# Two changes to a four-layer graph attention kernel: a separate input buffer, and score products with the row tile stationary

## The edit

It has two parts. The input of the next pair gets a buffer of its own, xin; the residual sums of both blocks go to xs, from which the output is stored, and x is loaded at the first block's residual sum instead of behind the second's. In the explicit scores, the operands change places: h's row tile is stationary and M moves, in two groups for each row tile that are 256 and 384 columns wide, with the host's transposition of two weights changed to fit. The widths per row tile were 256, 256, 384, 512 (UL) and 512, 384, 256, 256 (UR); they become 256, 256, 384, 384 (UA) and 384, 384, 256, 256 (UB).

```diff
@@ jobs_of
-            return [("V", b, l, 0)] + [(k, b, l, t) for t in range(NT) for k in ("UL", "UR")]
+            return [("V", b, l, 0)] + [(k, b, l, t) for t in range(NT) for k in ("UA", "UB")]
@@
+    def group_width(kind, t):
+        first = [2, 2, 3, 3][t]
+        return (first if kind == "UA" else NT + 1 - first) * P
+
+    def group_of(m, kind, t, c):
+        both = m.rearrange("p (side c) s -> p side c s", side=2)
+        if (kind, t) == ("UA", 0) or (kind, t) == ("UB", NT - 1):
+            return both[:, :, c, t * P:(t + 1) * P]
+        if kind == "UA":
+            return both[:, 0, c, 0:group_width(kind, t)]
+        return both[:, 1, c, S - group_width(kind, t):S]
@@ buffers
+        xin = [sb(f"xin{b}", [P, NT, D]) for b in range(2)]
         xs = [sb(f"x{b}", [P, NT, D]) for b in range(2)]
@@ SyncE: loads and stores
-                sp.dma_start(xs[b][:, HALVES[h], :], rows[:, HALVES[h], :]).then_inc(x_in[b][h].sem, 16)
+                sp.dma_start(xin[b][:, HALVES[h], :], rows[:, HALVES[h], :]).then_inc(x_in[b][h].sem, 16)
...
+                if s == "R" and l == 1 and not last:
+                    for h, tiles in enumerate(HALVES):
+                        sp.wait_ge(resid_done.sem, resid_done.at(it, (b, l, tiles.stop - 1)))
+                        load_x(b, it + 1, h)
                 if s == "R" and l == LAYERS - 1:
                     rows = out[it * 2 + b].rearrange("(t p) d -> p t d", p=P)
                     for h, tiles in enumerate(HALVES):
                         sp.wait_ge(resid_done.sem, resid_done.at(it, (b, l, tiles.stop - 1)))
-                        sp.dma_start(rows[:, tiles, :], n[:, tiles, :]).then_inc(stored[b].sem, 16)
-                        if not last:
-                            load_x(b, it + 1, h)
+                        sp.dma_start(rows[:, tiles, :], xs[b][:, tiles, :]).then_inc(stored[b].sem, 16)
                     if not last:
                         load_adjt(b, it + 1)
@@ TensorE: explicit scores
-                    if kind in ("UL", "UR"):
-                        side = int(kind == "UR")
-                        if i == 0:
-                            pe.wait_ge(mhi_done.sem, mhi_done.at(it, (b, l, (side + 1) * NC - 1)))
-                            pe.wait_ge(mlo_done.sem, mlo_done.at(it, (b, l, (side + 1) * NC - 1)))
+                    if kind in ("UA", "UB"):
+                        if kind == "UA" and i == 0:
+                            pe.wait_ge(mhi_done.sem, mhi_done.at(it, (b, l, 2 * NC - 1)))
+                            pe.wait_ge(mlo_done.sem, mlo_done.at(it, (b, l, 2 * NC - 1)))
                         cols = slice(i * P, (i + 1) * P)
-                        to = slice(0, max((i + 1) * P, MIN_COLS)) if side == 0 else slice(min(i * P, S - MIN_COLS), S)
                         dst = open_bank(job, it, last)
-                        split_product(dst[:, to], [(mhi[:, side * NC + c, cols], mlo[:, side * NC + c, cols],
-                                                    hthi[b][:, c, to], htlo[b][:, c, to])
-                                                   for c in range(NC)]).then_inc(full[kind].sem, 1)
+                        split_product(dst[:, 0:group_width(kind, i)],
+                                      [(hthi[b][:, c, cols], htlo[b][:, c, cols], group_of(mhi, kind, i, c), group_of(mlo, kind, i, c))
+                                       for c in range(NC)]).then_inc(full[kind].sem, 1)
@@ ScalarE: normalise_x
                     if last is not None:
-                        act.wait_ge(stored[b].sem, stored[b].at(it - b, "o"))
+                        act.wait_ge(resid_done.sem, resid_done.at(it - b, (b, LAYERS - 1, NT - 1)))
+                src = xin[b] if ph == 0 else xs[b]
@@ VectorE: masks on the scores, for each row tile t
-                        if t > 0:
-                            dve.tensor_tensor(e[:, t, 0:lo], source_of("UL", b, l, t)[:, 0:lo], adjt[b][:, t, 0:lo], ALU.mult)
-                        dve.tensor_tensor(lower[:, t, :], source_of("UL", b, l, t)[:, lo:lo + P], upper[:, t, :],
-                                          ALU.mult).then_inc(left_done.sem, 1)
-                        dve.wait_ge(full["UR"].sem, full["UR"].at(it, (b, l, t)))
-                        dve.tensor_tensor(e[:, t, lo:S], source_of("UR", b, l, t)[:, lo:S], adjs[b][:, t, lo:S],
-                                          ALU.mult).then_inc(right_done.sem, 1)
+                        if t == 0:
+                            dve.tensor_tensor(e[:, t, 0:P], ua[:, P:2 * P], adjs[b][:, t, 0:P], ALU.mult)
+                            dve.tensor_tensor(lower[:, t, :], ua[:, 0:P], upper[:, t, :], ALU.mult).then_inc(left_done.sem, 1)
+                            dve.wait_ge(full["UB"].sem, full["UB"].at(it, (b, l, t)))
+                            dve.tensor_tensor(e[:, t, P:S], ub[:, 0:S - P], adjs[b][:, t, P:S], ALU.mult).then_inc(right_done.sem, 1)
+                        elif t < NT - 1:
...
@@ VectorE: residual sums
+                        if l == 1 and t == 0:
+                            dve.wait_ge(stored[b].sem, stored[b].at(it - 1, "o"))
                         dve.wait_ge(affine_done.sem, affine_done.at(it, (b, l, t)))
-                        dst = xs[b] if l == 1 else n
-                        dve.scalar_tensor_tensor(out=dst[:, t, :], in0=n[:, t, :], scalar=0.0, in1=xs[b][:, t, :],
+                        dve.scalar_tensor_tensor(out=xs[b][:, t, :], in0=n[:, t, :], scalar=0.0, in1=(xin if l == 1 else xs)[b][:, t, :],
                                                  op0=ALU.max, op1=ALU.add).then_inc(resid_done.sem, 1)
@@ host
-    nc = _bacc.Bacc("TRN2", target_bir_lowering=False, num_devices=1)
+    nc = _bacc.Bacc("TRN2", target_bir_lowering=False, num_devices=1, dynamic_dma_scratch_size=1024)
...
-        give(name, a.transpose(0, 2, 1) if a.ndim == 3 else a)
+        give(name, a.transpose(0, 2, 1) if a.ndim == 3 and name not in ("L1_gnn_W_left", "L1_gnn_W_right") else a)
```

More of the change, by code:

```diff
@@ L210, in program @@
                           {"T": NC, "U": 1}.get(k, 0))
-                for k in ("T", "U", "M", "V", "HS", "D", "C", "UL", "UR")}
+                for k in ("T", "U", "M", "V", "HS", "D", "C", "UA", "UB")}
         row1_done = signal("row1_done", keys("E", SOFT, 1), 1, 1)
@@ L280, in program @@
         empties = {"T": relu_done, "U": exp_done, "M": mlo_done, "V": biased_done, "HS": hs_done,
-                   "D": dlo_done, "UL": left_done, "UR": right_done}
+                   "D": dlo_done, "UA": left_done, "UB": right_done}
         def w_turn(it, l):
@@ L410, in open_bank @@
                     s = empties[k] if k != "C" else ctx_done if l in SOFT else ectx_done
-                    if not (k == "M" and job[0] in ("UL", "UR")):
+                    if not (k == "M" and job[0] in ("UA", "UB")):
                         pe.wait_ge(s.sem, s.at(it - turn, (b, l, i)))
@@ L589, in normalise_x @@
                     if last is not None:
-                        act.wait_ge(stored[b].sem, stored[b].at(it - b, "o"))
+                        act.wait_ge(resid_done.sem, resid_done.at(it - b, (b, LAYERS - 1, NT - 1)))
+                src = xin[b] if ph == 0 else xs[b]
                 for t in range(NT):
-                    act.activation(n[:, t, :], xs[b][:, t, :], ACT.Identity, bias=xvec["off"][:, b, ph, t:t + 1],
+                    act.activation(n[:, t, :], src[:, t, :], ACT.Identity, bias=xvec["off"][:, b, ph, t:t + 1],
                                    scale=xvec["root"][:, b, ph, t:t + 1]).then_inc(xnorm_done.sem, 1)
@@ L687, in run @@
                     if last and (b, l) == (1, 3):
-                        act.wait_ge(stored[0].sem, stored[0].at(it, "o"))
+                        act.wait_ge(resid_done.sem, resid_done.at(it, (0, 3, NT - 1)))
                     if not soft:
@@ L734, in stats_x @@
                     dve.wait_ge(resid_done.sem, resid_done.at(it, (b, 1, t)))
-                dve.bn_stats(stats[:, t, :], xs[b][:, t, :]).then_inc(xstats_done.sem, 1)
+                dve.bn_stats(stats[:, t, :], (xin if ph == 0 else xs)[b][:, t, :]).then_inc(xstats_done.sem, 1)
             def aggregate_x(b, ph, it):
@@ L837, in run @@
                         lo = t * P
-                        dve.wait_ge(full["UL"].sem, full["UL"].at(it, (b, l, t)))
+                        dve.wait_ge(full["UA"].sem, full["UA"].at(it, (b, l, t)))
                         if t == 0:
                             dve.wait_ge(ahi_done.sem, ahi_done.at(it, (b, l, 0), 1))
-                        if t > 0:
-                            dve.tensor_tensor(e[:, t, 0:lo], source_of("UL", b, l, t)[:, 0:lo], adjt[b][:, t, 0:lo], ALU.mult)
-                        dve.tensor_tensor(lower[:, t, :], source_of("UL", b, l, t)[:, lo:lo + P], upper[:, t, :],
-                                          ALU.mult).then_inc(left_done.sem, 1)
@@ L847, in run @@
-                        dve.wait_ge(full["UR"].sem, full["UR"].at(it, (b, l, t)))
```

(15 more changed lines are left out.)

## What the kernel has to compute

```python
m_left  = einsum('bsh,oh->bso', h, W_left[l])
m_right = einsum('bsh,oh->bso', h, W_right[l])
u_left  = einsum('bih,bjh->bij', h, m_left) / temper
u_right = einsum('bih,bjh->bij', h, m_right) / temper
u = u_left * adj_tri + u_left * diag_mask + u_right * swapaxes(adj_tri, 1, 2)
delta_exp_u = exp(u) * adj
...
x = x + first_block(relu(layernorm(x)), adj, ...)
x = x + second_block(relu(layernorm(x)), adj, ...)
```

## Baseline

| | |
|---|---|
| median of the runs | 2727.66 us |
| the profiled execution | 2726.34 us, span 2724.6 us |
| TensorE matmul busy | 2563.4 us (94%), 14496 matmuls |
| VectorE busy | 1890.5 us (69%), 4324 instructions |
| GpSimd busy | 1485.7 us (55%) |
| ScalarE busy | 1171.8 us (43%) |
| mean granted TensorE clock | 0.983 |
| chain that ended last | TensorE 71%, VectorE 16%, issue 7% |

### Profiler output for the unedited kernel

How to read it: one execution, slowest core, us unless ns; L and a number is a source line. 1 busy time by engine, 2 the same in 40 slices (tenths; PEclk the granted TensorE clock), 3 DMA queues, 4 the chain that set the end, 5 groups by cost and what they waited for, 6 DMA issues and landing times.

```text
span 2724.6 us, 43464 instructions
## 1 busy us (share of the span) xinstructions
PE 2563.4 (94%) x14496; PEld 2413.6 (89%) x14496; DVE 1890.5 (69%) x4324; ACT 1171.8 (43%) x2116; POOL 1485.7 (55%) x1485
## 2 busy tenths in 40 slices
PE   7999989999899998999989999899998999999997
PEld 7989879899898998989989899898998989989896
DVE  4786767857678576785667856678576785677756
ACT  3434444444434443444434444334443344443443
POOL 4565455654456544565545655456554565555645
PEclk9999999999999999999999999999999999999999
DMA  4110121111211012110221101211012110121111
GB/s 152 36 35 21 64 97 36 36 30 59 92 36 36 30 64 88 36 36 30 64 88 36 36 30 64 88 36 36 30 64 88 36 36 30 64 89 33 35 30 33
DMA packets 88579, 139.94 MB, mean 51 GB/s; under 512 B 4848, under 2 KB 71920, under 8 KB 88304
## 3 DMA queue, kind: packets, MB, share of 16 engines
q1 hardware_dynamic: 88304, 136.60, 15.6%
HBM read 124.00 MB, written 12.58 MB: 50 GB/s over the span
## 4 chain that ended last, share of the span: by engine, by line
PE 71%; DVE 16%; issue 7%; ACT 3%; POOL 3%; DVEq 1%; ACTq 0%; POOLq 0%
PE bank L425 67%; PE bank L467 3%; DVE biased L716 2%; DVE n L950 2%; DVE e L816 2%; DVE stats L735 1%; DVE x L955 1%; DVE rmax L749 1%; ACT n L698 1%; DVE n L955 1%; DVE diag_scratch L759 1%; ACT whi L575 1%; POOL linlo L980 1%; PE bank L526 1%; ACT n L592 1%
## 5 line engine op out<-in xcount | busy, mean ns | idle before, releaser
L425 PE MATMUL bank<-whi,hThi 128*128 128x384 f32 x1536 | 523.3, 341 | 28.6 <-DVE biased L716 15.6
L425 PE MATMUL bank<-wlo,hThi 128*128 128x384 f32 x1536 | 517.1, 337 | 0.0
L425 PE MATMUL bank<-whi,hTlo 128*128 128x384 f32 x1536 | 516.8, 336 | 0.0
L980 POOL TENSOR_TENSOR vlo<-biased,vhi 128x384 fp32r<-128x384 f32 x256 | 254.9, 998 | 284.1 <-ACT vhi L580 283.4
L999 POOL TENSOR_TENSOR hTlo<-hTf,hThi 128x512 fp32r<-128x512 f32 x192 | 251.8, 1321 | 195.6 <-DVE hThi L788 195.6
L425 PEld LDWEIGHTS bank<-whi,hThi 128*128 128x128 f32 x1536 | 288.7, 188 | 39.5 <-DVE biased L716 22.4
L425 PEld LDWEIGHTS bank<-wlo,hThi 128*128 128x128 f32 x1536 | 288.8, 188 | 1.3
L425 PEld LDWEIGHTS bank<-whi,hTlo 128*128 128x128 f32 x1536 | 288.4, 188 | 0.0
L425 PE MATMUL bank<-hThi,vhi 128*128 128x256 f32 (+2 forms) x768 | 255.9, 333 | 27.5 <-issue 22.1
L975 POOL TENSOR_TENSOR wlo<-wraw,whi 128x1152 fp32r<-128x1152 f32 x99 | 262.5, 2683 | 8.3 <-ACT whi L575 8.3
L1042 POOL TENSOR_TENSOR e<-e,lower 128x128 f32<-128x128 f32 x128 | 92.4, 722 | 317.1 <-DVE e L848 317.1
(11 more groups left out here) (127 smaller groups left out, 6476.0 us busy)
## 6 DMA issues: line engine op xcount, KB each, us to landing
adjT<-in_adj_t_dram SPq DMA_DIRECT2D x16, 1024.0 KB, 8.0
adj<-in_adj_dram SPq DMA_DIRECT2D x16, 1024.0 KB, 10.3
x<-in_x_dram SPq DMA_DIRECT2D x32, 384.0 KB, 4.7
out_dram<-n SPq DMA_DIRECT2D x32, 384.0 KB, 3.2
wraw<-in_L_gnn_Wl_dram SPq DMA_DIRECT2D x17, 576.0 KB, 5.9
wraw<-in_L_gnn_Wr_dram SPq DMA_DIRECT2D x17, 576.0 KB, 4.7
wraw<-in_L_gnn_Ws_dram SPq DMA_DIRECT2D x17, 576.0 KB, 4.1
wraw<-in_L_gnn_W_left_dram SPq DMA_DIRECT2D x16, 576.0 KB, 4.9
```

Source lines behind the costliest of these rows:

```text
L425: ins = pe.matmul(dst, a, c, start=(k == 0), stop=(k == total - 1))
L980: pool.tensor_tensor(dst, biased[:, biased_done.index[(b, l, i)] % RING, :], hi.bitcast(F32), ALU.subtract).then_inc(vlo_done.sem, 1)
```

## Forecast, written ahead of the run

The prediction took TensorE to bound the kernel where the score products are made. Its terms, 16.8 - 14 + 11, gave about 14 us gained: 2714 us, range 2696 to 2733.

## Timing with the edit

Run time stayed within half a per cent, up by 0.35%.

| | before | after |
|---|---|---|
| median, 14 runs each | 2727.21 us (2725.92 to 2729.62) | 2737.96 us (2732.11 to 2742.62) |
| the profiled execution's span | 2724.6 us | 2737.8 us |
| TensorE matmul busy | 2563.4 us | 2542.8 us |
| mean granted TensorE clock | 0.983 | 0.976 |

The change made the kernel slower: ratio 1.0035, 95% interval 1.0027 to 1.0043. TensorE has 20.6 us less to do and the kernel takes 10.8 us more.

A forecast was written before the change was run, and what follows sets the result against it.

The forecast's parts named there:

- The loads of x, moved away from the loop's turn: At loop's turn: VectorE's 3.25 us stand, if instruction fetch behind the queue, shrinks 1.5 us a turn, about 11 us.
- The two middle score stages: Second and third of a pair's four score stages: low halves ready in time, 16 x 1.05 = 16.8 us gained.
- The first and the fourth stage: Score stages where VectorE's six low halves come late: no gain, about 1 us each lost to clock, 14 us.
- The way to the other side: Every first and fourth stage loses 1.7 us to clock, turn gives nothing: 10 us slower, 2738 us; slower 0.18.

## Looking back

### Why the prediction was wrong

It forecast 2714 us, 14 us faster, and the kernel became 10.8 us slower, 2737.96 us. The main cause of the outcome is the early loading of x. With the buffer part alone the kernel took 2738.91 us against 2728.55; with both parts, and only the loads of x put back between the stores, 2729.57 us. The score part alone took 2728.68 us: its gain was eaten inside the kernel.

VectorE stands (is idle) twice at each turn of the loop: ahead of the bias add of the next pair's first value tile, and then between two small memsets.

- **The loads of x, moved away from the loop's turn, were to give VectorE 1.5 us a turn, about 11 us in all: this is the step that failed, in its sign.** The reading that VectorE stands there behind the loads was right for the second stand: with the adjacency and weight loads held back, it fell from between 3.0 and 5.2 us to 1.6 us a turn, and the kernel took 2723.13 us. What failed was to count bytes. The loads of x had stood in front of the adjacency's in one queue and kept them back. With x gone, the adjacency's first load is issued 0.8 to 1.3 us behind the end of the residual sum instead of 1.9 to 2.4 us (in one turn at 1722.80, with the sum's end at 1721.96; before at 1717.84, with its end at 1715.66), and the second stand grew from 20.2 to 27.7 us over the six turns, though less was left to move. TensorE's waits for VectorE's bias adds grew with it, from 15.6 to 22.6 us. The prediction also took seven turns; the loop goes back six times, since the last pair is peeled off. In place of 11 us gained, 10.4 us were lost.
- **The two middle score stages were to gain 16.8 us: right.** A stage fell from 11.57 to 10.60 us, 15.5 us in sum.
- **The first and the fourth stage were to gain nothing, since their first group now waits for all six low halves of M from VectorE, and to lose about 1 us each to the clock, 14 us in all: right, by about the amount.** They lost 7.9 and 4.8 us over all pairs, 12.7 us in sum. The first group starts 1.8 us later in both. The fourth stage's columns, from the first matmul, took 10.59 us where its clock stayed up (five pairs), so that they were done when the old ones were, 10.69 us behind the last low half of M against 10.73; where the clock fell (three pairs) they took 12.13 us. In the first stage the lower level lasted 32.7 us over the eight pairs against 23.9 before; at half speed that is 4.4 us of the 7.9. The rest fits the rows too: before, part of the slow stretch passed while TensorE worked on the left group, ahead of the last low half (from 1550.3 to 1551.64 in the pair shown), and cost little there. With the first group again taking only left columns, which wait for three low halves, the two stages were 18.7 us shorter than in the changed kernel and the middle ones 7.0 us longer, and the kernel took 2719.39 us.
- **Missed: 4.3 us in the context product behind the fourth stage,** 0.6 us in each of seven pairs. Before and after, it ends 7.12 to 7.14 us behind GpSimd's last low half of a value tile, and that one hangs on VectorE by way of ScalarE. VectorE works from its last mask on the second row tile almost without a wait, and that mask starts 5.63 us behind the last low half of M, where the clock stays up, and before it started 5.14 us behind it (one pair of each below; the low halves end at 1674.96 and 1680.74). Before, the first group was done ahead of the last low half, and 9 x 1152 columns lay between that and the mask; now 9 x 1280 do, and the difference is 0.53 us at 0.456 ns a column. The columns saved in the later row tiles come when VectorE is already behind. With the first group taking left columns only, that mask starts at 5.14 again and the context product ends where it did before, though TensorE is through the scores 0.5 us sooner. So these rows put the end there down to VectorE's chain and not to TensorE; no run took VectorE's work away to test it.

```profile
1680.11 0.56 DVE L848 TENSOR_TENSOR e<-bank,adj 128x384 f32<-128x384 f32 x1 [0.64 <-PE bank L425]
```

```profile
1686.37 0.56 DVE L872 TENSOR_TENSOR e<-bank,adj 128x384 f32<-128x384 f32 x1 [0.76 <-PE bank L443]
```

- **Missed: 5.9 us behind the turn.** Of these, 3.6 lie in the context product that follows TensorE's long stand there: its matmuls run at the lower level for 17.3 us over seven pairs, before for 9.4 us. The other 2.3 are the second graph's value products, 17.58 us in each pair against 17.25. Why was not tried.
- **The way to the other side** was named with 2738 us, from every first and fourth stage losing 1.7 us to the clock and nothing at the turn. The time came out there, the way did not: the score part alone lost 0.1 us, the early loads of x the rest.

On the turn, the Trainium skill, "Runtime: NRT & Kernel Launch", section on instruction fetch mechanics, says that a taken branch to a target outside the two pages held forces a fetch by DMA before execution goes on. The trace agrees as far as it shows it: the stands come only where the loop goes back. Where the kernel after passes from the loop's last turn into the peeled pair, VectorE does not stand (its timeline there):

```profile
2400.86 3.58 DVE L985 SCALAR_TENSOR_TENSOR x<-n,x 128x384 f32<-128x384 f32 x4
2404.36 0.54 DVE L733 TENSOR_TENSOR biased<-bank,bias 128x384 f32<-128x384 f32 x1
2404.86 0.07 DVE L825 MEMSET vhi<- 128x16 f32 x1
...
2404.89 0.07 DVE L826 MEMSET vlo<- 128x16 f32 x1
```

The residual sum, the bias add and the two memsets follow one another at once; at a turn back there are 2 to 3 us ahead of the bias add and 3 to 5 us between the memsets. The memsets are past there before the same loads are issued, from 2405.18 us on, so this passage shows that the stands belong to the way back, and nothing of the loads.

What joins the loads to the second stand is one packet of an instruction queue, 8 KB. From the DMA view of the kernel after, 1724.7 to 1730 us, which holds the second stand, packets, MB and share of the engines by queue:

```profile
q1 hardware_dynamic: 895, 1.79, 99.9%
q14 instruction: 1, 0.01, 0.4%
```

The data queue holds the engines for 99.9% of that stretch. The packet starts at 1727.89, and the stand ends at 1729.69. At all 42 turns of the seven kernels exactly one packet of this queue starts between the start of the bias add and the end of the second stand, and the stand ends 1.76 to 1.85 us behind its start in 38 of them and at most 2.25 us in the others. With the adjacency and weight loads held back the packet starts 0.3 to 0.5 us behind the start of the bias add, with those loads in the queue 1.4 to 4.2 us. On average over the six turns that is 2.2 to 2.4 us in the three kernels that load x at the turn, and 3.4, 3.5 and 2.6 us in the changed kernel, the buffer part alone and the kernel with left columns first. So the second stand is as long as this packet is late, and it is late behind the data. That it holds VectorE's instructions, and that the adjacency's earlier place is what makes it later, fits these numbers but is argued, not shown; the 2.6 us came with the same order of loads as the 3.4.

The same section of the Trainium skill calls the cost of crossing from one such page of instructions to the next "mostly hidden". If the second stand is such a crossing, which no run shows, it was not hidden here: it took 4.9 us in the turn shown.

### What to carry to other kernels

Before a load is moved earlier, ask what stood behind it in its queue and what now comes sooner: here the adjacency and weights met VectorE's stand at the loop's turn sooner, and taking bytes away made it longer (20.2 to 27.7 us over six turns). When operands change places so that a group needs both halves of a product, look at who makes the last half at each place where the group occurs; the saved columns came home only where VectorE was already done with all six low halves. Where two unlike changes come together, run each alone first: here 1.0001 and 1.0034 told in one step which of them to look into.

### What the runs showed of the hardware

At the loop's turn VectorE stands twice. The first stand, ahead of the bias add, was 2.0 to 3.0 us in all seven kernels, whatever was loaded. The second, between two memsets of 72 ns with no semaphore between them, was 2.5 to 5.5 us (six kernels) with the adjacency and weight loads in the queue and 1.54 to 1.67 us with them held back. It ended 1.76 to 2.25 us behind the start of one 8 KB packet of an instruction queue, at all 42 turns.

A stand of TensorE of 2.5 us ahead of the fourth stage brought the clock down in three of eight pairs of one execution and left it up in five: 12.13 or 10.59 us for the same stage, nothing between. Over the four kernels with that stand it came down in 14 of 32 pairs. A stand of 0.6 to 0.7 us at the same place did it in none of 24 (three kernels), but in these three a stand of 2.1 us ahead of the first stage did it in 22 of 24. So the stand's length alone does not tell. The Trainium skill, "TensorE: Matmul & The Clock Gate", part 1, says that the chip's watch on TensorE runs freely and that the moment of a change therefore varies with where the first matmul lands; the two lengths of this stage fit that.
